# A new order of work for four engines, without the zero matmuls from the LSTM on

### What is the reference?

```python
x = _layernorm(x + _L0_gnn_ref(x, adj, L0_gnn_Wqkv, L0_gnn_Wo), axis=-1)                     # causal attention
x = _layernorm(x + _L1_gnn_ref(x, adj, L1_gnn_W, L1_gnn_a), axis=-1)                         # graph attention
x = _layernorm(x + _L2_gnn_ref(x, adj, L2_gnn_Wg0, L2_gnn_bg0, ..., L2_gnn_bhh), axis=-1)    # 2 GCN layers, LSTMs
x = _layernorm(x + _L3_gnn_ref(x, adj, adj, L3_gnn_Wc, L3_gnn_bc, ..., L3_gnn_be3), axis=-1) # Chebyshev, attention, MLP

# in _L2_gnn_ref: four LSTMs, over windows of 1, 2, 3 and 4 tokens, each on the result of the one before
g = x_t @ Wih.T + h @ Whh.T + bias
i, f, gg, o = jnp.split(g, 4, axis=-1)
c = jax.nn.sigmoid(f) * c + jax.nn.sigmoid(i) * jnp.tanh(gg)
h = jax.nn.sigmoid(o) * jnp.tanh(c)

# in _L3_gnn_ref
lam_max = eig[-1] + 1e-08                       # largest eigenvalue of L
L_norm = 2.0 * L / lam_max - jnp.eye(N, dtype=L.dtype)
h = jax.nn.relu(_layernorm(jnp.einsum('mn,bnf->bmf', L_norm, x) @ Wc + bc, g1, be1))
x1 = h + x
attn = jax.nn.softmax(scores, axis=-1)          # 4 heads, masked by the graph
x2 = _layernorm(x1 + o, g2, be2)
m = jax.nn.gelu(x2 @ W1 + b1, approximate=False) @ W2 + b2
return _layernorm(x2 + m, g3, be3)
```

### What was edited?

All four lists of words have a new order; the same work is in them, but for the words that issue fills. `fill_products`, `fill_mask` and `fill_up`, with 31 of the 39 zero matmuls, are gone; the 8 at the start stay. `add_rows` stands earlier on VectorE, ahead of `symmetric`, and counts its second step on another semaphore, so the numbers that GpSimd and TensorE wait for are changed. No arithmetic of the output is changed. The diff, with the whole list of TensorE, the head of VectorE's, and the functions:

```diff
@@ -77,103 +77,101 @@
 
 
 TENSOR = """
-    first_fill:0 fuse:0 keys:0 fuse:1 values:0 scores:0 keys:1 sum_squares:0 values:1 scores:1 squaring:0 squaring:1
-    keys:2 sum_diagonal:2 turn_probs:0 fuse_layer_1:0 squaring:2 scores:2 squaring:3 mix:0 turn_probs:1 squaring:4
-    keys:3 values:2 mix:1 values:3 scores:3 turn_probs:2 sum_diagonal:5 turn_x:4 squaring:5 mix:2 scores:4 squaring:6
-    turn_x:5 turn_probs:3 values:4 mix:3 squaring:7 scores:5 turn_probs:4 turn_x:6 sum_diagonal:8 values:5 squaring:8
-    mix:4 squaring:9 scores:6 turn_probs:5 squaring:10 values:6 turn_x:7 sum_diagonal:11 mix:5 squaring:11 scores:7
-    squaring:12 turn_probs:6 squaring:13 values:7 sum_diagonal:14 squaring:14 mix:6 squaring:15 spread_1:0
-    turn_probs:7 squaring:16 project_1:0 spread_1:1 spread_2:0 mix:7 sum_diagonal:17 project_1:1 squaring:17
-    project_2:0 spread_2:1 spread_1:2 squaring:18 project_2:1 squaring:19 token_products:0 sum_diagonal:20 spread_1:3
-    squaring:20 project_1:2 squaring:21 token_products:2 project_1:3 squaring:22 spread_2:2 spread_2:3
-    token_products:4 project_2:2 sum_diagonal:23 token_products:6 squaring:23 project_2:3 squaring:24 state_products:6
-    token_products:1 squaring:25 token_products:3 rayleigh_product:0 token_products:8 rayleigh_sums:0
-    token_products:10 state_products:10 token_products:5 token_products:12 state_products:12 token_products:7
-    state_products:7 token_products:14 fill_products:9 token_products:9 token_products:16 state_products:16
-    fill_products:11 token_products:11 token_products:18 state_products:11 state_products:18 token_products:13
-    state_products:13 token_products:20 state_products:20 fill_products:15 token_products:15 t_turn_h:0
-    token_products:17 state_products:17 t_turn_h:1 token_products:19 t_spread:0 t_project:0 state_products:19
-    token_products:21 state_products:21 t_turn_x1:0 t_mask:0 t_mask:1 t_mask:2 t_mask:3 t_keys:0 t_queries:0
-    t_turn_h:2 t_scores:0 t_spread:1 t_project:1 t_values:0 t_fill:4 t_mask:4 t_fill:5 t_turn_h:3 t_turn_x1:1 t_mask:5
-    t_mask:6 t_mask:7 t_queries:1 t_spread:2 t_keys:1 t_project:2 t_turn_probs:0 t_values:1 t_turn_probs:1 t_scores:1
-    t_turn_probs:2 t_turn_probs:3 t_turn_inv:0 t_mix:0 t_turn_x1:2 t_fill:8 t_mask:8 t_spread:3 t_queries:2 t_out:0
-    t_keys:2 t_project:3 t_values:2 t_mask:9 t_mask:10 t_turn_probs:4 t_turn_probs:5 t_mask:11 t_turn_probs:6
-    t_turn_probs:7 t_turn_inv:1 t_scores:2 t_turn_x1:3 t_mix:1 t_queries:3 t_out:1 t_mask:12 t_mask:13 t_keys:3
-    t_mask:14 t_values:3 t_mask:15 t_turn_probs:8 t_turn_probs:9 t_turn_probs:10 t_turn_probs:11 m_turn:0 t_scores:3
-    t_turn_inv:2 t_mix:2 t_out:2 m_turn:1 m_fill:0 m_up:0 t_turn_probs:12 t_turn_probs:13 t_turn_probs:14
-    t_turn_probs:15 m_turn:2 t_turn_inv:3 m_up:1 t_mix:3 m_up:2 m_turn:3 t_out:3 m_down:0 m_turn:4 m_down:1 m_up:3
-    m_turn:5 m_down:2 m_down:3 m_up:4 m_up:5 m_turn:6 m_down:4 m_down:5 m_turn:7 m_up:6 m_up:7 m_down:6 m_down:7
+    first_fill:0 fuse:0 keys:0 fuse:1 keys:1 scores:0 scores:1 sum_squares:0 keys:2 values:0 scores:2 fuse_layer_1:0
+    turn_probs:0 squaring:0 values:1 squaring:1 mix:0 sum_diagonal:2 turn_probs:1 squaring:2 values:2 squaring:3
+    keys:3 squaring:4 mix:1 turn_probs:2 sum_diagonal:5 scores:3 squaring:5 mix:2 turn_x:4 values:3 squaring:6
+    scores:4 turn_probs:3 values:4 turn_x:5 squaring:7 mix:3 sum_diagonal:8 scores:5 squaring:8 turn_x:6 turn_probs:4
+    squaring:9 scores:6 squaring:10 mix:4 values:5 turn_probs:5 sum_diagonal:11 turn_x:7 squaring:11 mix:5 squaring:12
+    scores:7 squaring:13 values:6 sum_diagonal:14 turn_probs:6 squaring:14 values:7 squaring:15 mix:6 squaring:16
+    turn_probs:7 spread_1:0 sum_diagonal:17 spread_1:1 project_1:0 mix:7 squaring:17 spread_2:0 project_1:1
+    squaring:18 project_2:0 spread_2:1 spread_1:2 project_2:1 project_1:2 squaring:19 token_products:0 sum_diagonal:20
+    spread_1:3 squaring:20 token_products:2 squaring:21 project_1:3 squaring:22 spread_2:2 spread_2:3 token_products:4
+    sum_diagonal:23 project_2:2 token_products:6 project_2:3 squaring:23 state_products:6 squaring:24 token_products:1
+    squaring:25 rayleigh_product:0 token_products:3 token_products:8 rayleigh_sums:0 token_products:10
+    state_products:10 token_products:5 token_products:12 state_products:12 token_products:7 state_products:7
+    token_products:14 token_products:16 token_products:9 state_products:16 token_products:11 state_products:11 token_products:18 state_products:18 token_products:13 state_products:13
+    token_products:20 state_products:20 token_products:15 t_turn_h:0 token_products:17
+    state_products:17 t_turn_h:1 token_products:19 t_spread:0 t_project:0 state_products:19 token_products:21
+    state_products:21 t_turn_x1:0 t_mask:3 t_mask:0 t_keys:0 t_queries:0 t_turn_h:2 t_mask:2 t_mask:1 t_scores:0
+    t_spread:1 t_project:1 t_turn_h:3 t_values:0 t_mask:5 t_turn_x1:1 t_mask:6 t_queries:1
+    t_spread:2 t_keys:1 t_project:2 t_mask:7 t_values:1 t_turn_probs:0 t_turn_probs:1 t_turn_probs:2 t_turn_probs:3
+    t_mask:4 t_scores:1 t_turn_inv:0 t_turn_x1:2 t_mix:0 t_keys:2 t_queries:2 t_out:0 t_spread:3 t_mask:8
+    t_values:2 t_project:3 t_turn_probs:4 t_mask:11 t_turn_probs:5 t_turn_probs:6 t_mask:9 t_mask:10 t_scores:2
+    t_turn_probs:7 t_turn_inv:1 t_mix:1 t_turn_x1:3 t_out:1 t_keys:3 t_queries:3 t_values:3 t_mask:13 t_turn_probs:8
+    t_turn_probs:9 t_mask:12 m_turn:0 t_turn_probs:10 t_turn_probs:11 m_turn:1 t_mask:14 t_mask:15 t_scores:3
+    t_turn_inv:2 t_mix:2 t_out:2 m_turn:2 t_turn_probs:12 m_up:0 m_turn:3 t_turn_probs:13 t_turn_probs:14
+    t_turn_probs:15 t_mix:3 t_turn_inv:3 m_up:1 m_up:2 t_out:3 m_down:0 m_turn:4 m_down:1 m_up:3 m_turn:5 m_down:2
+    m_down:3 m_up:4 m_up:5 m_turn:6 m_down:4 m_down:5 m_turn:7 m_up:6 m_up:7 m_down:6 m_down:7
 """
...
 VECTOR = """
-    idle:0 copy_fused:0 copy_fused:1 symmetric:0 biased:0 row_max:0 norm_square:0 masks:0 first_power:0 keep_square:0
-    add_rows:0 keep_square:1 add_diagonal:2 biased:1 invert_trace:2 row_max:1 invert:0 keep_square:2 copy_fused_1:0
-    biased:2 keep_square:3 row_max:2 residual:0 stats:0 keep_square:4 invert:1 moments:0 add_diagonal:5 residual:1
...
+    idle:0 copy_fused:0 copy_fused:1 add_rows:0 symmetric:0 masks:0 biased:0 norm_square:0 row_max:0 biased:1
+    row_max:1 first_power:0 copy_fused_1:0 keep_square:0 invert:0 biased:2 keep_square:1 add_diagonal:2 invert:1
+    invert_trace:2 row_max:2 keep_square:2 residual:0 keep_square:3 stats:0 keep_square:4 moments:0 add_diagonal:5
...
@@ -398,16 +396,16 @@
         pool.wait_ge(s["sum_copied"], 1)
         pool.wait_ge(s["rows_loaded"], 32)
         nc.gpsimd.tensor_tensor(t["brow"][:, 3, :], t["brow"][:, 3, :], t["brow"][:, 0, :], ALU.add).then_inc(s["row_step"], 1)
-        pool.wait_ge(s["row_step"], 2)
+        pool.wait_ge(s["row_step"], 1)
         nc.gpsimd.tensor_copy(t["bpart"][:, 0, :, :], t["brow"][:, 1:7, :]).then_inc(s["parts_ready"], 1)
         pool.wait_ge(s["parts_ready"], 1)
         nc.gpsimd.tensor_tensor(t["bres"][:, :, :], t["brow"][:, 1:7, :], t["bpart"][:, 0, :, :], ALU.subtract).then_inc(s["row_step"], 1)
-        pool.wait_ge(s["row_step"], 3)
+        pool.wait_ge(s["row_step"], 2)
         nc.gpsimd.tensor_copy(t["bpart"][:, 1, :, :], t["bres"][:, :, :]).then_inc(s["parts_ready"], 1)
         pool.wait_ge(s["parts_ready"], 2)
         nc.gpsimd.tensor_tensor(t["bres"][:, :, :], t["bres"][:, :, :], t["bpart"][:, 1, :, :], ALU.subtract) \
             .then_inc(s["row_step"], 1)
-        pool.wait_ge(s["row_step"], 4)
+        pool.wait_ge(s["row_step"], 3)
         nc.gpsimd.tensor_copy(t["bpart"][:, 2, :, :], t["bres"][:, :, :]).then_inc(s["parts_ready"], 1)
 
     return dict(constants=constants, causal=causal, root=root, split_rows=split_rows)
@@ -444,7 +442,7 @@
     def fuse_layer_1(_):
 
         pe.wait_ge(s["gat_loaded"], 16)
-        pe.wait_ge(s["row_step"], 1)
+        pe.wait_ge(s["rows_ready"], 2)
         for j in range(2):
             x = nc.tensor.matmul(b_rows[:, j, :], t["W1gT"], t["avec"][:, j, :], start=True, stop=True)
         x.then_inc(s["summed"], 1)
@@ -492,7 +490,7 @@
         vec.tensor_tensor(t["cols"][:, 0:16], t["cols"][:, 0:16], t["cols"][:, 20:36], ALU.add).then_inc(s["rows_ready"], 1)
         for j in range(2):
             x = vec.tensor_scalar(t["avec"][:, j, :], t["ones"][:, :], t["cols"][:, 18 + j:19 + j], None, ALU.mult)
-        x.then_inc(s["row_step"], 1)
+        x.then_inc(s["rows_ready"], 1)
 
     def masks(_):
         dve.wait_ge(s["ident_ready"], 2)
@@ -1006,9 +1004,6 @@
     return dict()
 
 
-LSTM_FILL = {9: 8, 11: 4, 15: 3}
-MASK_FILL = {4: 4, 5: 4, 8: 4}
-UP_FILL = 4
 
 
 def lstm_tensor(nc, pe, t, s):
@@ -1053,11 +1048,6 @@
             if first:
                 m.then_inc(s["gate_done"][b], 1)
 
-    def fill_products(c):
-        k, b = cell(c)
-        after(pe, s["gate_ready"][b], gates_before(k))
```

(97 more changed lines are left out.)

19 lines of the change are left out of this document (12 added, 7 removed).

### What does the profiler show before the change?

How to read it: one execution, slowest core, us unless ns; L and a number is a source line. 1 busy time by engine, 2 the same in 40 slices (tenths; PEclk the granted TensorE clock), 3 DMA queues, 4 the chain that set the end, 5 groups by cost and what they waited for, 6 DMA issues and landing times.

```text
span 239.5 us, 4754 instructions; the slowest of 8 cores (236.8 to 239.5 us)
## 1 busy us (share of the span) xinstructions
...
## 2 busy tenths in 40 slices
...
DMA packets 5322, 7.21 MB, mean 30 GB/s; under 512 B 1201, under 2 KB 3761, under 8 KB 5042
## 3 DMA queue, kind: packets, MB, share of 16 engines
...
## 4 chain that ended last, share of the span: by engine, by line
PE 61%; ACT 18%; DVE 11%; issue 6%; DMA 2%; POOL 0%; POOLq 0%; ACTq 0%; SPq 0%; DVEq 0%
PE bank L1068 8%; ACT raw L1319 6%; PE bank L1043 4%; ACT gate L1085 3%; PE bank L666 3%; PE bank L702 3%; PE bank L1021 3%; PE bank L540 3%; PE bank L1023 3%; PE bank L1022 3%; ACT raw L1310 3%; DMA x<-in_xT_dram 2%; PE bank L675 2%; DVE mlp_st L292 2%; PE bank L1198 2%
## 5 line engine op out<-in xcount | busy, mean ns | idle before, releaser
L1085 ACT ACTIVATE gate<-bank,cols 128x512 f32<-128x512 f32 (+2 forms) x78 | 40.7, 563 | 13.6 <-PE bank L1068 11.0
L1476 POOL TENSOR_TENSOR tr_rstd<-tr_mv,half 128x4 f32<-128x4 f32 x12 | 12.2, 1023 | 130.9 <-DVE tr_mv L300 130.9
L1068 PE MATMUL bank<-state,raw 128*128 128x256 f32 (+2 forms) x96 | 28.3, 439 | 0.2
L1021 PE MATMUL bank<-token_high,W_high 128*128 128x256 f32 (+2 forms) x60 | 22.2, 370 | 1.8 <-ACT gate L1085 1.8
L1319 ACT ACTIVATE raw<-bank,tr_top 128x128 f32<-128x128 f32 x64 | 22.7, 411 | 0.0
L1068 PEld LDWEIGHTS bank<-state,raw 128*128 128x128 f32 x96 | 17.6, 190 | 6.9 <-issue 2.9
L1023 PE MATMUL bank<-token_low,W_high 128*128 128x256 f32 (+2 forms) x60 | 19.7, 328 | 0.0
L1022 PE MATMUL bank<-token_high,W_low 128*128 128x256 f32 (+2 forms) x60 | 19.6, 327 | 0.0
L1319 ACT ACTIVATION_READ_ACCUMULATOR raw<-bank,tr_top 128x1 f32 x64 | 16.1, 252 | 0.0
L1099 ACT ACTIVATE gate<-cell 128x512 f32<-128x512 f32 (+2 forms) x22 | 11.1, 510 | 6.0 <-DVE cell L1131 4.3
L832 POOL TENSOR_TENSOR rstd<-mv,half 128x4 f32<-128x4 f32 x8 | 8.2, 1026 | 30.7 <-DVE mv L300 26.6
...
## 6 DMA issues: line engine op xcount, KB each, us to landing
...
bg<-bpart SPq DMA_DIRECT2D x9, 0.5 KB, 1.7
```

The lines of the kernel that those rows point to most:

```text
L1021: nc.tensor.matmul(bank(t, k, b, g), t["W_high"][:, q, g, :], high, start=True, stop=False)
L1068: nc.tensor.matmul(bank(t, k, b, g), t["raw"][:, 1, q * GATES + g, :], view(L["state"], k, b), start=False, stop=True) \
L1085: nc.scalar.activation(view(L["gate"][g], k, b), bank(t, k, b, g), ACT.Tanh if g == G else ACT.Sigmoid, bias=t["cols"][:, q * GATES + g:q ...
L1476: nc.gpsimd.tensor_tensor(rs[:, :], mv[:, 0, :, 1], t["half"][:, :], ALU.pow).then_inc(s["norms"][n]["rstd_ready"], 1)
```

### How fast was the old version?

| | before |
|---|---|
| time, median of 3 runs | 239.57 us (239.44 to 239.65) |
| the profiled execution's own time | 241.3 us |
| its span, slowest core (core 1); all cores | 239.5 us; 236.8 to 239.5 us |
| mean granted clock of TensorE, core 1 | 0.973 |
| busy: TensorE, VectorE, ScalarE, GpSimd | 89%, 72%, 73%, 21% |
| zero matmuls (L421) | 39, 11.5 us busy |

### What happened to the run time?

Change in run time: +0.76%.

| | before | changed |
|---|---|---|
| time, median of 4 runs each | 239.61 us (239.44 to 239.80) | 241.39 us (240.97 to 242.04) |
| ratio | | 1.0076, 95% interval 1.0051 to 1.0102 |
| profiled execution: its own time; its slowest core | 241.3; 239.5 us | 242.0; 240.2 us |
| spans of its 8 cores | 236.8 to 239.5 us | 237.2 to 240.2 us |
| mean granted clock of the 8 cores | 0.973 to 0.984 | 0.959 to 0.966 |

The changed kernel is slower by 0.76%. TensorE does less work, and still every core has a lower mean clock than any core of before. In a few executions cores of one die run longer than the others at a lower mean clock (0.87 on two cores and 258.56 us in one of the ten of experiment 1), and the ratios and medians here leave these out.

What follows compares the result with a forecast made beforehand. The prediction took TensorE as the bound from the LSTM stage to the last attention, ScalarE second. Fills giving back 1.3, 0.5 and 0.1 us, and nothing for the order, made 239.57 - 1.9, about 237.7 us, range 234.5 to 241.3 us.

Steps and rivals of the forecast that it cites:

- the fills on the chain give back about half of their 3.6 us: Three blocks of zero matmuls on the chain, 1.73, 0.86 and 1.04 us: removing them saves about half.
- the block in the LSTM stage: Zero matmuls ahead of `token_products:9`, 1.73 us on the chain: 1.3 us comes back.
- the one among the masks: Zero matmuls in front of products that are ready, 0.86 us on the chain: 0.5 us comes back.
- the one ahead of the MLP: Zero matmuls where ScalarE is full, 1.04 us on the chain: the product behind still waits, 0.1 us comes back.
- the largest block: The LSTM stage's zero matmuls, 1.73 us on the chain, counted to come back nearly whole, 1.3 us.
- held by TensorE: From the LSTM stage to the last attention TensorE is the bound, with ScalarE second.
- real work, `token_products:16` ahead of `token_products:9`, takes the place of the largest block: In the LSTM stage the moved product uses the gap, so the 1.73 us block gives back 1.3 us.
- the order counts for nothing but width: Moved work, such as earlier scores and later squarings, has slack and adds or removes no work: 0 us.
- the way to the other side: Unfilled TensorE waits halve its clock: 3 us more, 1 us of fills saved, near 241.5 us; chance of slower 0.26.

Runs made afterwards that it cites:

- experiment 1: The changed kernel with 16 zero matmuls put back into two waits of TensorE in the transformer stage: 239.20 us, ratio 0.9968 to the kernel before.

### Why was the prediction wrong?

The measured time is 241.39 us; 237.7 us was forecast, with a range up to 241.3 us.

**The main cause.** Without the zero matmuls TensorE stands in two waits of the last attention (1.73 and 1.11 us close together, and later 1.89 us), and behind each its granted clock falls from 2.4 to 1.2 GHz for 3.4 us or, at the first on a few cores, 6.8 us, on all 8 cores of the profile. A pair of products then takes 2.05 us in place of 1.1. With 16 zero matmuls put back into these two waits, and nothing else changed, the drops are gone and the kernel took 239.74 us against 242.55 us for the changed one beside it. That is 2.8 us, and the changed kernel's loss to the kernel before was 1.8 us at first and 2.7 us in this comparison. With the first wait alone filled, two of 8 cores had the second drop and took 15.5 us for the stretch behind it, where the six others took 14.0 us with the same list of work. The Trainium skill, TensorE: Matmul & The Clock Gate, section Terms, puts the penalty at the throttled time times one minus the ratio granted. By that a drop of 3.4 us to one half would cost 1.7 us, an estimate; the traces give 1.4 and 1.6 us, a little less. Why it is less was not tested; around the first drop TensorE is busy for 3.63 of 4 us.

**That the fills on the chain give back about half of their 3.6 us** failed, in all three terms (1.3 us for the block in the LSTM stage, 0.5 for the one among the masks, 0.1 for the one ahead of the MLP). With the 15 fills of the LSTM stage taken out of the old order, the stretch around the largest block took 13.9 us on cores that kept their clock, and 13.9 us with them. The product behind it waited for VectorE until the same moment. With all 31 taken out of the old order, the one core that kept its clock in the last attention took 14.5 us for the stretch with the block of the masks, as with it, and 5.5 us for the one with the block ahead of the MLP, as with it. The forecast took the stage for held by TensorE, as it was busy for 11.79 of 12 us there; 1.89 us of that were the zero matmuls themselves. A chain that passes through a fill says that the fill ended last, here 0.22 us before its successor could start, not that it held anything up.

**That real work, `token_products:16` ahead of `token_products:9`, takes the place of the largest block** was right as to the mechanism, but the gain belongs to the order and was booked to the removal, with 1.3 us. The new order with both waits filled was ahead by 2.1 us on core 0 at the 9th of the last attention's 64 exponentials; around the place of this block 13.9 us became 12.4 us.

**That the order counts for nothing but width** failed. On core 0, with the waits filled, the order brings 2.1 us up to the last attention, loses 1.2 us within it (from the 9th exponential to the 64th 43.2 us before, 44.4 us after) and brings 0.8 us behind it. By the median of all cores and runs it is worth 2.2 us (237.4 and 235.2 us); the two drops take 3.0 us.

**The clock had no term in the sum.** The forecast named it only as the way to the other side: the clock falls to half behind waits of a microsecond or more, costs 3 us, and with 1 us of fills saved the end is near 241.5 us. That mechanism came, and its 3 us too (1.4 and 1.6 us). That 241.5 us lies so near the measured 241.39 us is luck all the same: the fills saved nothing, the order, counted as nothing, won 2.2 us on the typical core, and the scatter between cores took about 1 us. All ways to a slower kernel together had a chance of 0.26. The rows showed a clock of 1.00 throughout, but with the fills in place, so they said nothing on what the waits would do without them. That was the step to distrust.

**The sum of the typical core** is 2.2 us won by the order and 3.0 us lost to the drops: 0.8 us slower, and the median of all core spans was 238.0 us in the four executions measured first, and 238.4 us in the later ten, where it was 237.4 us before. The time counts the slowest core, and there the loss is 1.8 us. The rest, about 1 us, is scatter between cores: a first drop of 6.8 us on one core, and a drop within the first 20 us on two, which cost about 1.3 and 2.4 us there by the end of the first attention (the profile's slowest cores, 239.2 and 240.2 us, are these two).

**The early drops** point at another part of the change. `add_rows` now stands ahead of `symmetric` on VectorE, and it waits for the transfer of `cols`; TensorE's `sum_squares` waits for the `sums` that `symmetric` makes. In the slowest core of the changed kernel (core 7):

```profile
11.09 0.17 DVE L490 TENSOR_TENSOR cols<-cols 128x16 f32<-128x16 f32 x1 [4.09 <-DMA cols<-in_cols_dram]
...
12.34 0.54 PE L438 MATMUL bank<-sums,ones 128*128 128x1 f32 x2 [2.23 <-DVE sums L471]
```

Its clock drops at 12.4 us. Of the 11 early drops in the five profiles with the new order, 9 come at or behind such a wait for `sums`, of 1.47 to 2.38 us, and 2 behind a wait of 1.51 and 1.70 us for the transfer of `x`. In the three profiles with the old order TensorE's longest wait between 3 and 20 us is 1.23 us, on the one core that has an early drop. No run put `add_rows` back alone, so that it costs the time is read from the traces and not shown. Open is how much of the lead before the last attention each engine's new list brings: they were not tried apart.
